# A two-layer graph network: the tables of the mean layers as three bf16 parts, four more bias rows in parts, and the squares of the keys ahead of the turned copies

## The chip, the cores and the metric

One core of a Trainium2 chip runs the whole program in one launch. The metric is the device time in microseconds; the kernel before takes 2964.01 us (median of three runs: 2966.97, 2964.01, 2955.48).

## The reference

There are 3125 nodes with 256 features and 50000 edges, sorted by destination; the destinations are drawn as the square of a uniform number, so low nodes have many edges and high ones few. Cut to what matters (all in float32):

```
xn = layernorm(x)
h1 = relu(mean(xn) @ W1l.T + b1l + xn @ W1r.T)      # mean: over the sources of a node's edges
h2 = relu(mean(h1) @ W2l.T + b2l + h1 @ W2r.T)
x  = x + mean(h2) @ W3l.T + b3l + h2 @ W3r.T + linear_attention(xn)
x  = x + half of the rows (by a router): (gelu(ln(x) @ w1 + b1) @ w2 + b2) * weight + ln(x)
xn = layernorm(x)
x  = x + graph_attention(xn, edges) + kv_mixer(xn)  # mixer: keys and values normed by head, b_qkv, b2
x  = x + experts(ln(x)) gated by softmax(ln(x) @ gW + gb), top 2 of 4, + shared MLP
```

## The kernel before, in words

The nodes lie in 25 blocks of 125 rows. Each engine has its own program; the order is written out by hand with semaphores.

**Setup.** The edges are loaded, turned, and cut into 98 groups of 4 tiles of 128 edges (`U` = 4). The first two blocks have the most edges, so a matrix of counts is made for them: VectorE writes one-hots of sources (line 768) and destinations (line 763), TensorE multiplies them (line 1487). Between the two counts VectorE normalises the rows of x into `h` (line 757, five groups of five blocks), and SP and ACT store each group to the DRAM table `tab[0]`, 1024 bytes a row (lines 439 and 1246). SP then loads the weights. At the end the counts are evacuated (line 775) and turned, the weights are turned, and three bias rows of the mean layers are cut into three bf16 parts each (lines 798 to 808) so that one bf16 matmul with ones adds them exactly. TensorE waits for this (`s_bias_parts`, line 1526).

**Three mean layers** (`LAYERS`). Blocks 0 and 1 are summed with the counts (line 1581, the matrix `adjr` is loaded by SP in five pieces, line 466). For blocks 2 to 24 the table is gathered: GpSimd issues an indirect DMA for each tile of 128 edges (line 606) into the ring `G`, 28 slots, 7 groups (`AHEAD`). It fetches 11 rounds of 7 groups a layer, more than the 71 that are used. SP waits for the tiles of a group and tells TensorE and GpSimd (line 473), after its adjacency loads in program order. VectorE makes a float32 one-hot of destinations for each tile (line 857), TensorE multiplies it with the gathered rows and a column of ones (line 1551). A zero matmul closes the block (line 1606). One block later come the mean (line 872), transposes (1561), the projections (1618 to 1621), in layer 0 also q, k, v (1630, 1632); ACT applies the relu (1322) and stores the row block into the next table (1324). In layer 2 VectorE norms the rows behind its one-hots (820 to 913).

**Feed-forward** (1665 to 1673; its bias is a float32 matmul with ones, 1669). **Key stage**: `rows_in`, `project`, `normed` for each block: VectorE normalises the row (998 to 1011), TensorE turns it (1705), ACT copies it twice (1356, 1357), TensorE projects it (1713, 1718, bias 1719), ACT squares keys and values (1361), VectorE reduces (1016), ACT takes the root (1363), VectorE scales (1022), GpSimd applies gain and offset (615, 617). **Mixer** (1765 to 1772, bias 1770). **Attention**: GpSimd gathers 1056 bytes a row (627) into the same buffer `G`. **Experts** at the end.

ACT's program in the key stage, before:

```
            with act.Fori(1, NB) as b:
                rows_in(b)        # root, then the two copies of the turned rows
                normed(b - 1)     # squares, then the root of their means
                table_rows(b)
```

## Time and profile before

| | |
|---|---|
| runs | 2966.97, 2964.01, 2955.48 us; median 2964.01 |
| profiled execution | 2970.97 us; its span 2969.0 us; mean granted clock 0.864 |
| TensorE matmul, VectorE, GpSimd, ACT busy | 2321.4, 1553.9, 1377.3, 385.1 us |
| DMA | 233.48 MB, of which GpSimd's queue 174.18 MB |
| gathers of the mean layers | 924, line 606 |

Times are in microseconds from the start of the span; the duration of one instruction is in ns where a row says so. An idle time in square brackets is that of the engine just before the instruction, with what ended it; "issue" means that nothing the profile shows was waited for. TensorE's matmuls are pipelined, so distances from start to start tell more than the duration of one.

### The profile page before, as it was taken

To read this page: it belongs to the slowest core of one execution; us is meant where nothing else is said; L and a number is where in the kernel's file an instruction comes from. 1 tells how busy PE (TensorE), PEld (TensorE's weight loads), DVE (VectorE), ACT (ScalarE), POOL (GpSimd) and SP (SyncE) were. 2 spreads that over 40 slices of the span, in tenths; PEclk is the share of its full clock that TensorE was granted. 3 is DMA by queue.
4 is the path that set the end of the run, shared out by engine and by line. 5 is a ranking of instruction groups with operands and counts; after the bars stand their busy time and mean duration, and the time that the engine had idled before them with its cause. 6 is when DMAs were issued, how large, how long until landed. Compare 5 with 4: busy or idle time off the path is not lost. (4 is left out here: it accounts for less than half of the span.)

```text
span 2969.0 us, 44675 instructions
## 1 busy us (share of the span) xinstructions
PE 2321.4 (78%) x8755; PEld 1563.6 (53%) x8756; DVE 1553.9 (52%) x4147; ACT 385.1 (13%) x964; POOL 1377.3 (46%) x1460
## 2 busy tenths in 40 slices
PE   5967788997778977777779987787666776765987
PEld 3635556665556765555555653444444444544444
DVE  6774344552334414555559526612566666665455
ACT  0000011120001111111112223321000000000222
POOL 0001777776777777775440003303777755440000
PEclk9978999998899999999989998877787777666898
DMA  1022333344333344333221010002555433330000
GB/s 50 0 81 88 117 110 111 113 117 130 111 110 114 114 133 133 109 103 89 71 65 22 5 35 19 19 3 65 128 128 130 122 95 90 79 85 5 12 16 16
DMA packets 131314, 233.48 MB, mean 79 GB/s; under 512 B 41234, under 2 KB 85154, under 8 KB 131028
## 3 DMA queue, kind: packets, MB, share of 16 engines
q0 software_dynamic: 63168, 174.18, 21.5%
q1 hardware_dynamic: 51278, 41.44, 4.5%
q10 hardware_dynamic: 16832, 17.46, 1.9%
q8 instruction: 14, 0.23, 0.0%
q14 instruction: 22, 0.18, 0.0%
HBM read 213.63 MB, written 19.36 MB: 78 GB/s over the span
## 5 line engine op out<-in xcount | busy, mean ns | idle before, releaser
L606 POOL DMA_INDIRECT G<-tab,idxc x924 | 883.1, 956 | 326.5 <-issue 262.3
L1551 PE MATMUL PS<-G,oh 128*125 x2232 | 602.0, 420 | 199.2 <-SPq L473 127.3
L1551 PEld LDWEIGHTS PS<-G,oh 128*125 128x125 f32 x2232 | 434.2, 204 | 337.2 <-issue 273.9
L857 DVE TENSOR_SCALAR oh<-iota,boff,dstf 128x125 f32<-128x125 f32 x1116 | 330.4, 362 | 469.3 <-PE PS L1551 393.1
L627 POOL DMA_INDIRECT G<-gtab,idx x392 | 405.9, 1035 | 315.7 <-issue 117.5
L1798 PE MATMUL PS<-bigq,oh 128*125 x976 | 364.1, 536 | 92.1 <-DVE oh L1118 91.6
L1798 PEld LDWEIGHTS PS<-bigq,oh 128*125 128x125 f32 x976 | 243.8, 262 | 154.2 <-issue 102.9
L1487 PE MATMUL PS<-G 128*125 128x512 bf16 (+1 forms) x812 | 172.3, 365 | 46.1 <-DVE G L768 44.7
L615 POOL TENSOR_TENSOR bigv<-bigv 125x512 f32<-125x512 f32 x25 | 35.5, 1421 | 322.3 <-DVE bigv L1022 322.3
L1487 PEld LDWEIGHTS PS<-G 128*125 x812 | 103.9, 140 | 114.7 <-issue 65.7
L1111 DVE TENSOR_TENSOR bigq<-G,bigq x122 | 150.0, 1230 | 25.6 <-issue 25.2
L768 DVE TENSOR_SCALAR G<-G 128x3126 bf16<-128x3126 f16 x116 | 120.0, 1036 | 39.3 <-PE PS L1487 39.2
L575 POOL MEMSET G<- 128x224 f32 x1 | 0.3, 284 | 232.8 <-PE PS L1498 232.8
L1091 DVE TENSOR_SCALAR bigq<-bigq,dcol (+1 forms) x122 | 44.7, 366 | 102.8 <-SPq L539 52.8
L1581 PE MATMUL PS<-bigx,wB 125*125 125x256 f32 x300 | 79.4, 429 | 22.5 <-DMA wB<-adj 12.3
L1786 PE MATMUL PS<-tabh,bigq 125*128 (+1 forms) x488 | 61.9, 188 | 44.6 <-DVE bigq L1091 42.1
L1786 PEld LDWEIGHTS PS<-tabh,bigq 125*128 (+1 forms) x488 | 41.6, 105 | 97.3 <-issue 74.4
L1118 DVE TENSOR_TENSOR oh<-iotab,dstf 128x250 f32 (+1 forms) x244 | 91.7, 412 | 1.1 <-PE PS L1798 0.5
L1618 PE MATMUL PS<-wA,rT 128*125 128x256 f32 x300 | 88.4, 419 | 3.0 <-ACT rT L1290 3.0
L1665 PE MATMUL PS<-bigk,wB 128*128 (+1 forms) x224 | 88.4, 553 | 1.2 <-ACT bigv L1305 0.9
L1673 PE MATMUL PS<-wB,G 128*125 128x256 f32 x400 | 88.2, 381 | 0.0
L1621 PE MATMUL PS<-wA,rT 128*125 128x256 f32 x300 | 85.4, 408 | 0.0
(373 smaller groups left out, 2918.6 us busy)
## 6 DMA issues: line engine op xcount, KB each, us to landing
G<-tab,idxc POOLq DMA_INDIRECT x924, 2.8
bigq<-drow SPq DMA_DIRECT2D x98, 125.0 KB
wB<-adj SPq DMA_DIRECT2D x25, 305.2 KB
G<-gtab,idx POOLq DMA_INDIRECT x392, 3.0
tab<-bigx ACTq DMA_DIRECT2D x50, 125.0 KB
xs<-in_x_dram ACTq DMA_DIRECT2D x25, 125.0 KB
gtab<-bigv SPq DMA_DIRECT2D x25, 125.0 KB
st<-gtab ACTq DMA_DIRECT2D x25, 125.0 KB
```

Source lines behind the costliest of these rows:

```text
L606: pool.indirect_dma_start(out=G[:, t, 0:D], out_offset=None, in_=tab[L][:, :], in_offset=bass.IndirectOffsetOnAxis(ap=idxc[:, t:t + 1], ax ...
L627: pool.indirect_dma_start(out=G[:, t % SLOTS, :], out_offset=None, in_=gtab[:, :], in_offset=bass.IndirectOffsetOnAxis(ap=idx[:, t:t + 1], ...
L768: dve.tensor_scalar(ohS[u % 2], siota, srcf[:, ds(q % NG * U + u, 1)], None, ALU.is_equal).then_inc(s_src_onehot, 1)
L857: dve.tensor_scalar(oh[:, u, :], iota[:, :], boff[:, ds(b, 1)], dstf[:, ds((q + base) % NG * U + u, 1)], ALU.add, ALU.is_equal).then_inc(s ...
L1111: dve.tensor_tensor(w[:, :, 0:D].rearrange("p u (h f) -> p u h f", h=4), G[:, ds(q % AHEAD * U, U), 0:D].rearrange("p u (h f) -> p u h f", ...
L1118: dve.tensor_tensor(oh[:, u:u + 2, :], iotab[:, ds(b % 2, 1), :].broadcast_to((128, 2, P)), dstf[:, ds(q % NG * U + u, 2)].rearrange("p (u ...
L1487: m = pe.matmul(B[k][0:P, 0:n], ohD[:, ds((q + b) % 2 * U + u, 1), :].rearrange("p a n -> p (a n)"), ohS[u % 2][:, 512 * k:512 * k + n], s ...
L1551: m = pe.matmul(sums_of(L, b), oh[:, u, :], G[:, ring(q, u), 0:D + 1].rearrange("p a d -> p (a d)"), start=first and u == 0, stop=False, s ...
L1618: pe.matmul(O, rT[:, 0, c * P:c * P + P], WrT[:, L, c, :], start=(c == 0), stop=False)
L1665: x = pe.matmul(B[m % 4][:, 0:n], w1[:, c, m * 128:m * 128 + 128], xlT[:, c, ds(g * TOK, n)], start=(c == 0), stop=(c == KC - 1))
L1786: m = pe.matmul(PS[:, ds(4 + n % 2, 1), 24 * u:24 * u + 24].rearrange("p a h -> p (a h)"), ohT[:, ds(n % 2, 1), u * ET:u * ET + ET].rearra ...
L1798: pe.matmul(S, oh[:, u, :], wh[:, ds(n % 2 * U + u, 1), :].rearrange("p a d -> p (a d)"), start=False, stop=False, skip_group_check=True). ...
```

## The change

The tables of the mean layers become bf16 with three parts a row (1536 bytes), whose sum is the float32 value. The ring has 5 groups (`AS`) instead of 7 and lies over the same memory as `G`; 15 rounds of 5 groups are fetched a layer. The one-hots are bf16, and a tile is three bf16 matmuls, the smallest part with the column of ones first. Table 0 is cut by ACT and GpSimd into `stages`, table 1 and 2 by ACT and VectorE (`split`), with the store one block later. The bias rows of the feed-forward, of the keys and values, of the mixer and of the gates are cut into parts as well and added with one bf16 matmul. In the key stage ACT makes the squares of the block before right after its first root. Some semaphores are merged (`s_setupT_out`, `s_edge_rows`, `s_kmax_mm`); this is left out below.

```diff
+AS = 5
+PITCH = 3 * D + 4
-        G = sb("G", [128, SLOTS, GR])
+        ring_ = sb("ring", [128, AS * U * PITCH // 2])
+        G = ring_[:, 0:SLOTS * GR].rearrange("p (s d) -> p s d", s=SLOTS)
+        Gs = ring_[:, :].bitcast(BF16).rearrange("p (s d) -> p s d", s=AS * U)
-        tab = [nc.dram_tensor(f"tab{k}", [N, D], F32, kind="Internal").ap() for k in range(3)]
+        tab = [nc.dram_tensor(f"tab{k}", [N, 3 * D], BF16, kind="Internal").ap() for k in range(3)]
         @block.sync
-            for g in range(0, 5, 2):
-                sp.wait_ge(s_normed, 5 * g + 5)
-                sp.dma_start(tabb[0][:, 5 * g:5 * g + 5, :], h[0:P, 5 * g:5 * g + 5, :]).then_inc(s_table0, 16)
+            for g in range(5):
+                sp.wait_ge(s_h_rests, 2 * g + 2)
+                sp.dma_start(tabb[0][:, 5 * g:5 * g + 5, :, :].rearrange("p r k d -> p r (k d)"), stages[g].rearrange("p r k d -> p r (k d)")).then_inc(s_table0, 16)
...
-                    for t in range(AHEAD):
+                    for t in range(AS):
         @block.gpsimd
+            for g in range(5):
+                if g:
+                    pool.wait_ge(s_h_rests, 2 * g)
+                pool.wait_ge(s_h_parts, 2 * g + 1)
+                pool.tensor_tensor(rests, h[0:P, 5 * g:5 * g + 5, :], stages[g][:, :, 0, :], ALU.subtract).then_inc(s_h_rests, 1)
+                pool.wait_ge(s_h_parts, 2 * g + 2)
+                pool.tensor_tensor(stages[g][:, :, 2, :], rests, stages[g][:, :, 1, :], ALU.subtract).then_inc(s_h_rests, 1)
...
-                indices(0, 4, 0)
+                indices(0, 3, 0)
-                    for g in range(AHEAD):
+                    for g in range(AS):
                         if g == 2:
-                            pool.wait_ge(s_landed[L], k * AHEAD + 1)
-                            indices(4, AHEAD, j + 2)
+                            pool.wait_ge(s_landed[L], k * AS + 1)
+                            indices(3, AS, j + 1)
-                        if g == AHEAD - 1:
-                            pool.wait_ge(s_landed[L], k * AHEAD + 4)
-                            indices(0, 4, j + 1)
+                        if g == AS - 1:
+                            pool.wait_ge(s_landed[L], k * AS + 3)
+                            indices(0, 3, j + 1)
-                            pool.indirect_dma_start(out=G[:, t, 0:D], out_offset=None, in_=tab[L][:, :],
+                            pool.indirect_dma_start(out=Gs[:, t, 0:3 * D], out_offset=None, in_=tab[L][:, :],
         @block.vector
                 dve.wait_ge(s_count_sum, b + 1)
+                if b == 1:
+                    dve.wait_ge(s_table0, 5 * 16)
...
+            def three_parts(to, b, width, n):
...
+            for k in range(4):
+                three_parts(blh[:, k, :], bl[:, k, :] if k < 3 else b2r[:, :], D, 7 * k)
...
-                        dve.tensor_scalar(oh[:, u, :], iota[:, :], boff[:, ds(b, 1)], dstf[:, ds((q + base) % NG * U + u, 1)], ALU.add, ALU.is_equal).then_inc(s_onehot[L], 1)
+                        dve.tensor_scalar(ohb[:, u, :], iota[:, :], boff[:, ds(b, 1)], dstf[:, ds((q + base) % NG * U + u, 1)], ALU.add, ALU.is_equal).then_inc(s_onehot[L], 1)
+                def split(b):
+                    n = (L * NB + b) * 3
+                    dve.wait_ge(s_relu, L * NB + b + 2)
+                    dve.tensor_tensor(xls, blk(x1_all, b), parts[:, 0, :], ALU.subtract).then_inc(s_parts, 1)
+                    dve.wait_ge(s_parts, n + 1)
+                    dve.tensor_copy(parts[:, 1, :], xls).then_inc(s_parts, 1)
+                    dve.wait_ge(s_parts, n + 2)
+                    dve.tensor_tensor(parts[:, 2, :], xls, parts[:, 1, :], ALU.subtract).then_inc(s_parts, 1)
                     if after and L < 2:
+                        split(b - 2)
                         follow(b - 2)
...
+            dve.wait_ge(s_prep, 8)
+            for k, (lo, b) in enumerate(((0, bkv[:, 0:D]), (D, bkv[:, D:2 * D]), (2 * D, b2m), (3 * D, gbr))):
+                three_parts(mbh[:, lo:lo + b.shape[1]], b, b.shape[1], 29 + 7 * k)
         @block.scalar
-            for g in range(1, 5, 2):
+            for g in range(5):
                 act.wait_ge(s_normed, 5 * g + 5)
-                act.dma_start(tabb[0][:, 5 * g:5 * g + 5, :], h[0:P, 5 * g:5 * g + 5, :]).then_inc(s_table0, 16)
+                act.activation(stages[g][:, :, 0, :], h[0:P, 5 * g:5 * g + 5, :], ACT.Copy).then_inc(s_h_parts, 1)
+                act.wait_ge(s_h_rests, 2 * g + 1)
+                act.activation(stages[g][:, :, 1, :], rests, ACT.Copy).then_inc(s_h_parts, 1)
...
                     if after:
+                        if L < 2:
+                            act.wait_ge(s_parts, (L * NB + t) * 3 + 3)
+                            act.dma_start(tab[L + 1][ds(t * P, P), :], parts.rearrange("p k d -> p (k d)")).then_inc(s_stored, 16)
...
-                            act.activation(blk(x1_all, t), psO[0:P, 0:D], ACT.Relu).then_inc(s_relu, 1)
-                            act.wait_ge(s_relu, L * NB + t + 2)
-                            act.dma_start(tab[L + 1][ds(t * P, P), :], blk(x1_all, t)).then_inc(s_stored, 16)
+                            act.activation(blk(x1_all, t), psO[0:P, 0:D], ACT.Relu)
+                            if L or not (isinstance(b, int) and b == 1):
+                                act.wait_ge(s_stored, (L * NB + t) * 16)
+                            act.activation(parts[:, 0, :], psO[0:P, 0:D], ACT.Relu).then_inc(s_relu, 1)
...
             with act.Fori(1, NB) as b:
-                rows_in(b)
+                row_devs(b)
+                squares(b - 1)
+                turned_rows(b)
                 normed(b - 1)
         @block.tensor
-                        m = pe.matmul(sums_of(L, b), oh[:, u, :], G[:, ring(q, u), 0:D + 1].rearrange("p a d -> p (a d)"),
-                                      start=first and u == 0, stop=False, skip_group_check=True)
+                        S = sums_of(L, b)
+                        row = lambda lo, hi: Gs[:, ring(q, u), lo:hi].rearrange("p a d -> p (a d)")
+                        pe.matmul(S, ohb[:, u, :], row(2 * D, 3 * D + 1), start=first and u == 0, stop=False, skip_group_check=True)
+                        for k in range(2):
+                            m = pe.matmul(S[:, 0:D], ohb[:, u, :], row(k * D, k * D + D), start=False, stop=False, skip_group_check=True)
...
-                    pe.matmul(B[4 + k][0:P, 0:D], ones[:, :], b2r[:, :], start=True, stop=False)
+                    pe.matmul(B[4 + k][0:P, 0:D], onesh[:, :], blh[:, 3, :], start=True, stop=False)
...
+            pe.wait_ge(s_bias_parts, 57)
...
-                pe.matmul(kv_of(b), ones[:, :], bkv, start=False, stop=True).then_inc(s_proj, 1)
+                pe.matmul(kv_of(b), onesh[:, :], mbh[:, 0:2 * D], start=False, stop=True).then_inc(s_proj, 1)
...
-                    pe.matmul(B[4 + k][0:P, 0:D], ones[:, :], b2m, start=True, stop=False)
+                    pe.matmul(B[4 + k][0:P, 0:D], onesh[:, :], mbh[:, 2 * D:3 * D], start=True, stop=False)
...
-                pe.matmul(psO[0:P, 0:4], ones[:, :], gbr, start=False, stop=True).then_inc(s_gates, 1)
+                pe.matmul(psO[0:P, 0:4], onesh[:, :], mbh[:, 3 * D:3 * D + 4], start=False, stop=True).then_inc(s_gates, 1)
```

`three_parts` is the loop of seven VectorE instructions that cut a bias row before (lines 798 to 808), made a function; in it a cast, a subtraction, a product, a cast, a subtraction and two scalar_tensor_tensors follow each other with waits.

## Rows read from the trace of the kernel before

**Rows 1.** The page's first part: busy time, share of the span, instructions.
```profile
PE 2321.4 (78%) x8755; PEld 1563.6 (53%) x8756; DVE 1553.9 (52%) x4147; ACT 385.1 (13%) x964; POOL 1377.3 (46%) x1460
```

**Rows 2.** Timeline of TensorE, line 1606: start, duration, instruction; blocks' closing matmuls.
```profile
296.44 0.32 PE L1606 MATMUL PS<-zrow 1*125 1x257 bf16 x1
...
656.24 0.32 PE L1606 MATMUL PS<-zrow 1*125 1x257 bf16 x1
699.73 0.32 PE L1606 MATMUL PS<-zrow 1*125 1x257 bf16 x1
...
1055.10 0.32 PE L1606 MATMUL PS<-zrow 1*125 1x257 bf16 x1
...
1234.17 0.32 PE L1606 MATMUL PS<-zrow 1*125 1x257 bf16 x1
...
1543.19 0.32 PE L1606 MATMUL PS<-zrow 1*125 1x257 bf16 x1
```

**Rows 3.** Gathers of both lines (ns min/median/max, first and last start), and POOL's timeline.
```profile
L606 POOL DMA_INDIRECT G<-tab,idxc x924: 942/946/1194, 243.2 to 1549.4; - x185
L627 POOL DMA_INDIRECT G<-gtab,idx x392: 942/946/1993, 2040.3 to 2662.3; - x196
296.91 0.19 POOL L585 COPY idxc<-idx 128x12 int32 x1 [43.84 <-SPq L473]
298.85 0.95 POOL L606 DMA_INDIRECT G<-tab,idxc  x1 [0.31 <-issue]
```

**Rows 4.** Timelines of SP and TensorE where layer 2 begins.
```profile
1082.10 3.02 SPq L466 DMA_DIRECT2D wB<-adj  x5
1087.31 6.02 PE L1581 MATMUL PS<-bigx,wB 125*125 125x256 f32 x20 [5.65 <-DMA wB<-adj]
```

**Rows 5.** Timelines of VectorE and TensorE in the counts; L757: last group of rows.
```profile
177.94 1.70 DVE L757 TENSOR_SCALAR bigx<-bigq,mv 125x256 f32<-125x256 f32 x5
122.14 1.04 DVE L768 TENSOR_SCALAR G<-G 128x3126 bf16<-128x3126 f16 x1 [0.54 <-PE PS L1487]
184.00 54.78 PE L1487 MATMUL PS<-G 128*125 128x512 bf16 x252 [27.27 <-DVE G L768]
```

**Rows 6.** Timelines of VectorE and POOL in the key stage.
```profile
1767.21 0.41 DVE L1009 TENSOR_SCALAR xls<-x1s,lst 125x256 f32<-125x256 f32 x1
1776.25 1.30 DVE L1009 TENSOR_SCALAR xls<-x1s,lst 125x256 f32<-125x256 f32 x1
1776.14 1.26 POOL L617 TENSOR_TENSOR bigv<-bigv 125x512 f32<-125x512 f32 x1
```

**Rows 7.** Timelines of VectorE (first bias row, start of the second) and TensorE.
```profile
256.80 0.27 DVE L798 CAST blh<-bl 3x256 bf16<-3x256 f32 x1
257.11 0.41 DVE L800 TENSOR_TENSOR ty<-bl,blh 3x256 f32<-3x256 f32 x1
259.49 0.28 DVE L798 CAST blh<-bl 3x256 bf16<-3x256 f32 x1
265.49 13.79 PE L1581 MATMUL PS<-bigx,wB 125*125 125x256 f32 x50 [9.33 <-PEq L1526]
```

**Rows 8.** Timeline of TensorE, sums of one late block of layer 2.
```profile
1514.05 3.41 PE L1551 MATMUL PS<-G,oh 128*125 x8 [3.58 <-DVE oh L857]
1520.26 3.89 PE L1551 MATMUL PS<-G,oh 128*125 x16
```

**Rows 9.** Groups of instructions by line: count, busy us, mean ns, idle before.
```profile
L1669 PE MATMUL PS<-b2r,ones 1*125 1x256 f32 x50 | 12.6, 388 | 0.0
L1770 PE MATMUL PS<-bigv,ones 1*125 1x256 f32 x50 | 20.6, 497 | 5.6 <-ACT bigq L1393 5.6
```

**Rows 10.** Line 1716, once a block (first and last start), and VectorE's timeline.
```profile
L1716 PEldq FUSED_REGOPS  x23: 42/42/42, 1778.9 to 1931.4; - x23
1779.25 0.69 DVE L1016 TENSOR_REDUCE bigv<-bigv 125x16 f32<-125x512 f32 x1 [1.24 <-ACT bigv L1361]
```

More of the change, by code:

```diff
@@ L100, in build @@
         qT = sb("qT", [128, KC * P])
-        ty = sb("ty", [P, D])
-        xs = sb("xs", [P, D])
-        x1s = sb("x1s", [P, D])
-        xls = sb("xls", [P, D])
+        scratch = sb("scratch", [P, 4 * D])
+        ty, xs, x1s, xls = [scratch[:, k * D:(k + 1) * D] for k in range(4)]
+        parts = scratch[:, 0:3 * D // 2].bitcast(BF16).rearrange("p (k d) -> p k d", k=3)
         lst = sb("lst", [P, 2, 10])
@@ L231, in build @@
         srcf = flat[:, 5192:5192 + NG * U]
+        stages = [t.bitcast(BF16).rearrange("p (r k d) -> p r k d", r=5, k=3) for t in (wB[0:P, 0:1920], wB[0:P, 1920:3840], bigk[0:P, 3125:5045], bigv[0:P, 0:1920], bigq[0:P, 0:1920])]
+        rests = bigk[0:P, 5045:5045 + 5 * D].rearrange("p (r d) -> p r d", r=5)
+        ohb = oh[:, :, :].rearrange("p u n -> p (u n)")[:, 0:U * P // 2].bitcast(BF16).rearrange("p (u n) -> p u n", u=U)
         counts = [bigk[0:P, k * N:k * N + N] for k in range(ND)]
@@ L284, in build @@
         s_relu = sem("s_relu")
+        s_parts = sem("s_parts")
+        s_h_parts = sem("s_h_parts")
+        s_h_rests = sem("s_h_rests")
         s_out_free = sem("s_out_free")
@@ L459, in _ @@
             sp.wait_ge(s_adj_kept, 32)
-            rounds = sp.value_load(turns[0:1, 3:4], min_val=1, max_val=NB * TURNS)
+            rounds = sp.value_load(turns[0:1, 3:4], min_val=1, max_val=NB * (NG // AS + 1))
             for L in LAYERS:
@@ L537, in _ @@
                     sp.wait_ge(s_dst_row, k * (AHEAD * 16) + (t * 16 + 16))
-                    sp.wait_ge(s_slots[1][t], rounds * 64 + (k * 64 + 64))
+                    sp.wait_ge(s_slots[1][t], rounds * 64 + (k * 64 + 64) if t < AS else k * 64 + 64)
                     sp.sem_inc(s_landed[3], 1)
@@ L790, in _ @@
                 W = (WlT if k < 3 else WrT)[:, k % 3, :, :]
-                dve.tensor_copy(W, B[6 + k % 2][:, :].rearrange("p (c o) -> p c o", c=KC)).then_inc(s_wT_out, 1)
-            n = 0
-            rest1, rest2, acc = [t[0:3, 0:D] for t in (ty, xs, xls)]
-            for k in range(3):
-                b, bh = bl[:, k, :], blh[:, k, :]
-                mid = x1s[0:3, 0:D // 2].bitcast(BF16)
-                dve.tensor_copy(bh, b).then_inc(s_bias_parts, 1)
+                dve.tensor_copy(W, B[6 + k % 2][:, :].rearrange("p (c o) -> p c o", c=KC)).then_inc(s_setupT_out, 1)
+            def three_parts(to, b, width, n):
+                rest1, rest2, acc = [t[0:3, 0:width] for t in (ty, xs, xls)]
+                mid = x1s[0:3, 0:D // 2].bitcast(BF16)[:, 0:width]
+                dve.tensor_copy(to, b).then_inc(s_bias_parts, 1)
                 dve.wait_ge(s_bias_parts, n + 1)
-                dve.tensor_tensor(rest1, b, bh, ALU.subtract).then_inc(s_bias_parts, 1)
-                dve.tensor_scalar(acc, bh, ident[0:3, 0:1], None, ALU.mult).then_inc(s_bias_parts, 1)
+                dve.tensor_tensor(rest1, b, to, ALU.subtract).then_inc(s_bias_parts, 1)
+                dve.tensor_scalar(acc, to, ident[0:3, 0:1], None, ALU.mult).then_inc(s_bias_parts, 1)
                 dve.wait_ge(s_bias_parts, n + 3)
@@ L1357, in rows_in, with squares, normed @@
                 act.activation(xT(b), two(psH), ACT.Copy).then_inc(s_ln2_T_out, 1)
-            def normed(b):
+            def squares(b):
                 act.wait_ge(s_proj, b * 2 + 2)
                 act.activation(sq, kv_of(b), ACT.Square).then_inc(s_kv_dev, 1)
+            def normed(b):
                 act.wait_ge(s_kv_normed, b * 3 + 5)
@@ L1372, in _ @@
             act.activation(actw[:, :], eps[0:P, :], ACT.Sqrt).then_inc(s_ln2_T_out, 1)
-            rows_in(0)
+            row_devs(0)
+            turned_rows(0)
             table_rows(0)
             with act.Fori(1, NB) as b:
-                rows_in(b)
+                row_devs(b)
+                squares(b - 1)
+                turned_rows(b)
                 normed(b - 1)
                 table_rows(b)
+            squares(NB - 1)
             normed(NB - 1)
@@ L1531, in _ @@
                         m = pe.transpose(psA[:, c * P:c * P + P], rm[:, c * 128:c * 128 + 128], ident[0:P, 0:P])
-                    m.then_inc(s_kmaxT, 1)
+                    m.then_inc(s_kmax_mm, 1)
                     pe.wait_ge(s_kmax, 3)
-                    pe.matmul(psA[0:P, 0:D], ones128[:, :], dg[:, :, :].rearrange("p c n -> p (c n)"), start=True, stop=True).then_inc(s_kmax_rows, 1)
+                    pe.matmul(psA[0:P, 0:D], ones128[:, :], dg[:, :, :].rearrange("p c n -> p (c n)"), start=True, stop=True).then_inc(s_kmax_mm, 1)
                     pe.matmul(psC[:, 0:D + KC], zrow[:, 0:128], zrow[:, 0:D + KC], start=True, stop=False, skip_group_check=True)
```

118 lines of the change are left out of this document (58 added, 60 removed).

## The prediction

> **What bounds the kernel now.** I read the busy totals first: no engine is full, TensorE leads with 78% and GpSimd has 46% [rows 1]. So the limit changes by stage, and I took the block ends next: the zero matmul that closes each block's sum [rows 2]. In layer 0 blocks 1 to 24 close between 296.4 and 656.2, in layer 1 between 699.7 and 1055.1. These two take 359.8 and 355.4 us although their work per block differs, which points to something both share: the gathers. A gather keeps GpSimd for 0.946 us and the next starts 0.30 us later [rows 3], so 1.25 us each. The 71 groups of edges from block 2 on are 284 gathers; 8 are issued ahead, and 276 x 1.25 = 345 us is the pace of a layer; the index copies between the rounds and the last block's own work, estimated at 10 us, bring it to layer 1's 355. Layer 0 is 4 us over that, because its late blocks give TensorE a little more than the 10 us that the gathers need. Layer 2 is different: its last 17 blocks close from 1234.2 to 1543.2, 18.2 us a block, while at most three groups a block would need 15 us. There VectorE and TensorE wait for each other: the sums of a block start 3.58 us after TensorE has run out of work, when the first one-hots arrive [rows 8].
>
> Two waits at the layer ends matter as well. GpSimd stops after two groups until SP reports a landing, and SP first has to prefetch the adjacency: 43.8 us in layer 0 [rows 3]. At the end of layer 1 it is the other way round: SP still counts the landings of unused groups (77 are fetched, 71 used), issues the last adjacency loads only at 1082.1, and TensorE stands for 5.65 us [rows 4] and then, at the next pieces, three times for about one, 8.7 us in all.
>
> **The change part by part.**
>
> *Setup, table 0 (cost).* Until now the table is stored straight from the normalised rows. Now ten POOL subtractions over 125x1280 and ten ACT copies stand in front of it, from the time that the first group of rows is normalised (about 172; the last ends at 179.6 [rows 5]). POOL needs 1.26 us for 125x512 [rows 6], so about 3.15 us for 1280 and 31 us for ten. That stretch is the second count, in which VectorE makes one-hots of 1.04 us, one per 1.45 us, with gaps of 0.3 to 0.54 us, and TensorE is the bound (54.8 us without a pause [rows 5]). The two engines don't run side by side on such work: the same VectorE instruction takes 0.41 us alone and 1.30 us when POOL's tensor_tensor is under way, and it ends just after POOL's [rows 6]. So each subtraction stops the one-hots for 3.15 us, of which the gaps absorb some 0.8 us. Two subtractions fall on the normalising (6 us), eight on the count: 8 x 2.4 = 19 us, plus some slow matmuls behind the stops: +26 us. Bounds: +5 if the gaps and buffers take most of it, +45 if each stop also drops TensorE to its lower clock for a few microseconds. The weight loads on SP queue behind the last table store; with the count ending later they still come before TensorE's turn, cost nothing, and are late by up to 10 us if POOL is starved instead (inside the bounds).
>
> *Bias rows in parts (cost).* One row costs seven VectorE instructions, from 256.80 to 259.49, 2.69 us, and TensorE waits 9.33 us for these [rows 7]. A fourth row there: +2.7. The four rows ahead of the key stage (three of width 256, one of width 4) stand between the centring of the biases and the first row block, with TensorE waiting behind them: 3 x 2.69 + 1.4 = +9.5.
>
> *Gathers.* 75 groups are fetched instead of 77, of 1536 bytes a row instead of 1024. The price of a gather on POOL for longer rows is not in the trace; the nearest row is the gather of 1056 bytes in the attention layer, with the same 942 to 946 ns as the 1024 [rows 3]. I take 0: POOL writes as many addresses as before. Bounds: nothing below (a row can't get cheaper by being longer), and above +0.1 us, 10% for 50% more bytes, which would be 60 us. The ring has 5 groups for 7. POOL may issue group j once group j-4 is begun, so TensorE can be some 11 us late before POOL stops, and its longest other work in a block is about 6 us in layer 0: nothing. In layer 2 the lead is not used up, since late blocks ask for less than POOL delivers: nothing.
>
> The two groups fewer bring the landings of layer 1 to an end 10 us earlier; SP then issues the adjacency loads as TensorE frees the pieces, and the 8.7 us of waiting go. GpSimd's own restart moves forward with it. Layer 2 starts 9 us sooner: -9.
>
> *Sums in bf16.* Now a tile is two passes of 257 columns: 3.89 us for 16 instructions, 0.243 us each, 0.486 a tile; behind the idle it takes 0.85 [rows 8]. A bf16 matmul of the count has 446 columns on average and takes 54.8/252 = 0.217 us [rows 5]; columns at 2.4 GHz make 0.186 of that, 0.03 is overhead, as it is in the float32 passes. Three of 256 columns: 3 x 0.138 = 0.41 us, at the lower clock 0.73. That is 0.3 us a group, 0.5 behind the idle. Layer 0 falls to the gather's pace, and the last group of layers 0 and 1 ends sooner: -5. In layer 2 the chain of a block holds the first group, half of the second, and any beyond the third: 0.65 us x 17 = -11. Bounds: 0, if the sequencer, which has three moving addresses to work out instead of one, needs 0.48 a tile; -25 at bare columns.
>
> The Trainium skill, "TensorE: Matmul & The Clock Gate", section Back-to-back issue gap, gives 262 cycles for 256 columns, 0.109 us at 2.4 GHz. By that a tile takes 0.33 us, the layers gain some 10 us more than by the rows, and the sum below would be about 2926; no row shows 256 columns in bf16 back to back.
>
> *Splitting the rows of layers 0 and 1.* VectorE gets two tensor_tensors and a cast a block, 0.41, 0.27 and 0.41 us as with the bias rows [rows 7], ACT one activation of 0.4; the store moves one block later. VectorE is half idle there and the gathers set the pace: nothing, except at the end of a layer, where the split stands in front of the softmax and of the next layer's first VectorE step: 2 x 1.2 = +2.4. ACT's wait for the earlier store is covered by the projections. A cast may hold a gather a moment: gathers of the attention layer, which run beside bf16 work, reach 1.99 us, those of these layers at most 1.19 [rows 3]. I take +4 (50 casts x 0.08); bounds 0 and 14 (50 x 0.28).
>
> The Trainium skill, "SBUF — State Buffer", section SBUF: two separate sides, says that while VectorE runs in its two-port mode GpSimd can't write the descriptors of its DMAs. By that rule every cast that meets a gather would delay it, which is the upper bound. The rows show a median of 946 ns with VectorE's one-hots beside all of them, which speaks for the small value.
>
> *Bias matmuls.* One bf16 matmul takes the place of two float32 passes. The feed-forward spends 12.6 us on 25 rows, the mixer 20.6 [rows 9], in stretches where TensorE has no pause between them. A bf16 row of 256 takes about 0.15 us (0.25 behind a change to float32): -8 and -11. Those in the key stage and the gates are not on the chain: 0.
>
> *Squares first.* A block of the key stage takes 6.93 us (22 steps from 1778.9 to 1931.4), and VectorE stands 1.24 us in each for the squares, which ACT makes only after two copies that wait for TensorE's transposes [rows 10]. The projection of the block before is finished by then, so the squares can be made before VectorE gets there. ACT's root then comes just after the copies, about when VectorE's reduction ends. 24 x 1.2 = -29. If that cover fails, the root waits for the second copy, 0.3 us a block.
>
> **The sum.** Gains 9 + 5 + 11 + 8 + 11 + 29 = 73; costs 26 + 2.7 + 9.5 + 2.4 + 4 = 44.6; together -28 us. The profiled execution took 2971.0 us (span 2969.0), 7 us above the median of the three runs, 2964.0. So 2943 by the profile's own time, and 2936 against the median, which I forecast.
>
> **The rivals.**
> *Dear setup.* If the stops cost 45 us, the sum is 2955. For it: VectorE's 0.89 us of loss [rows 6]; against: a gap after each one-hot. *Cheap setup.* If POOL slips into the gaps, or VectorE goes first and the tail is short, +5: 2915. *Sums don't get faster.* The change then doesn't do what it says: three matmuls cost as much as two passes, 2936 + 16 = 2952. For it: three moving addresses a tile; against: 0.03 us overhead in both kinds now. *Gathers pay for length* (slower). POOL is the bound of layers 0 and 1 and of the first third of layer 2, some 630 gathers. At 0.045 us more each the whole gain of 28 us is gone; at +0.1 the time is 2999. For it: the rows grow by half and land later; against: 942/946 ns at both lengths [rows 3].
>
> **How the numbers follow.** Forecast 0.44 (2920 to 2949), cheap setup 0.17, dear setup 0.16, sums unchanged 0.11, dear gathers 0.12. Runs of this kernel differ by up to 0.4%, so 0.5%, 15 us, is about what a measurement can tell: faster means below 2949, slower above 2979. The forecast and the cheap setup are faster, and about a fifth of the next two cases: 0.66. Slower are most of the dear gathers (0.10), and a dear setup together with unchanged sums (2971 and more, 0.04): 0.14. What is left, 0.2, lies within 0.5%. The range leaves out the extremes of the cheap setup and the dear gathers: 2900 to 2975.
>
> **What would show it.** In the new profile the second count should close near 265 instead of 239, with VectorE's one-hots waiting beside POOL's subtractions; the gathers should keep a median of 946 ns and layer 1 its 355 us; TensorE's wait for the adjacency near 1087 should be gone; layer 2's late blocks should take 17.5 us; the key stage 5.7 us a block; the stretch before it should be 9.5 us longer. The prediction is wrong if gathers exceed 1.0 us, if the count doesn't move, or if the key stage keeps 6.9.

## The result, and the profile after

The changed kernel took 2949.82, 2946.77, 2940.94, 2943.59 and 2949.95 us, median 2946.77; the kernel before, in five runs, 2965.86. The ratio is 0.9943 with a 95% interval of [0.9924, 0.9961]: faster by 0.6%. The profiled execution took 2949.8 us (span 2948.1), 21 us less than that of before. The forecast was 2936 us, -28 us against the kernel before; measured are -21 us between the profiled executions and -19 us between the medians. The time lies in the range that was given, but the parts of the sum are not the parts that were forecast. This table is made from the starts of the closing matmuls of the blocks, of the first matmul behind the feed-forward, of the projections of keys and values, and of the mixer's last products:

| stretch (us) | before | after | difference | predicted |
|---|---|---|---|---|
| start to the close of layer 0, block 1 | 296.4 | 311.2 | +14.8 | +28.7 |
| to the close of layer 1, block 1 | 403.3 | 410.8 | +7.5 | |
| layer 1, blocks 1 to 24 | 355.4 | 361.1 | +5.7 | +1.4 with the line above |
| to the close of layer 2, block 1 | 49.2 | 45.3 | -3.9 | -9 |
| layer 2, blocks 1 to 24 | 438.9 | 445.9 | +6.9 | -11 |
| to the end of the feed-forward | 213.6 | 204.4 | -9.2 | -8 |
| to the first projection of the key stage | 9.3 | 18.7 | +9.4 | +9.5 |
| first to last projection of the key stage | 168.5 | 140.5 | -28.0 | -29 |
| to the mixer's first product | 28.1 | 25.6 | -2.5 | 0 |
| mixer, first to last product | 78.3 | 54.9 | -23.4 | -11 |
| the rest | 928.1 | 929.9 | +1.8 | 0 |

The first five lines are the tables in bf16 with their ring of 5 groups, and the fourth bias row of the setup: they cost 31 us where 10 were expected. The next five are the bias rows and the squares: they gain 54 us where 38 were expected. Two errors of opposite sign made a good total.

The page's first part, the gathers (ns min/median/max, first and last start) and the closing matmuls of blocks 1 and 24 of the three layers, after:

```profile
PE 2269.8 (77%) x9771; PEld 1564.2 (53%) x9772; DVE 1646.5 (56%) x4332; ACT 412.8 (14%) x1024; POOL 1395.2 (47%) x1470
...
L620 POOL DMA_INDIRECT ring<-tab,idxc x900: 941/947/1202, 258.5 to 1580.5; - x180
```
```profile
311.20 0.32 PE L1654 MATMUL PS<-zrow 1*125 1x257 bf16 x1
...
680.24 0.32 PE L1654 MATMUL PS<-zrow 1*125 1x257 bf16 x1
...
722.02 0.32 PE L1654 MATMUL PS<-zrow 1*125 1x257 bf16 x1
...
1083.13 0.32 PE L1654 MATMUL PS<-zrow 1*125 1x257 bf16 x1
...
1128.38 0.32 PE L1654 MATMUL PS<-zrow 1*125 1x257 bf16 x1
...
1574.26 0.32 PE L1654 MATMUL PS<-zrow 1*125 1x257 bf16 x1
```

A gather of 1536 bytes keeps GpSimd as long as one of 1024 [rows 3]. But layer 0 now takes 369.0 us between these closes for 359.8 [rows 2], and layer 1 361.1 for 355.4.

**Setup.** Timelines of GpSimd (first two and last subtraction), VectorE and TensorE; start, duration, instruction, idle before:

```profile
173.64 2.89 POOL L585 TENSOR_TENSOR bigk<-bigx,wB 125x1280 f32<-125x1280 f32 x1 [166.11 <-ACT wB L1276]
177.91 2.62 POOL L587 TENSOR_TENSOR wB<-bigk,wB 125x1280 bf16<-125x1280 f32 x1 [1.38 <-ACT wB L1278]
...
206.62 2.87 POOL L587 TENSOR_TENSOR bigq<-bigk,bigq 125x1280 bf16<-125x1280 f32 x1 [1.38 <-ACT bigq L1278]
```
```profile
178.11 6.28 DVE L771 TENSOR_SCALAR bigx<-bigq,mv 125x256 f32<-125x256 f32 x5
...
191.24 8.47 DVE L782 TENSOR_SCALAR ring<-ring 128x3126 bf16<-128x3126 f16 x4
```
```profile
206.28 47.86 PE L1532 MATMUL PS<-ring 128*125 128x512 bf16 x224 [4.48 <-DVE ring L782]
254.07 1.53 PE L1543 MATMUL PS<-zrow 1*125 1x512 bf16 x7
```

Five normalisations that took 1.70 us [rows 5] take 6.28 beside two subtractions, four source one-hots take 8.47 us where one takes 1.04. After the last subtraction TensorE counts on without a pause, as before; the count closes at 254.1 for 238.8 (184.00 + 54.78, [rows 5]).

**Sums.** Timeline of TensorE in a late block of layer 0: the tiles of the first group, then tiles of the loop over the other groups and the first tile of the next one (line 1598 is a tile's first matmul, 1600 the other two):

```profile
627.09 0.27 PE L1598 MATMUL PS<-ring,oh 128*125 x1
627.20 0.38 PE L1600 MATMUL PS<-ring,oh 128*125 x2
627.42 0.27 PE L1598 MATMUL PS<-ring,oh 128*125 x1
...
630.08 0.32 PE L1598 MATMUL PS<-ring,oh 128*125 x1
630.24 0.41 PE L1600 MATMUL PS<-ring,oh 128*125 x2
630.57 0.32 PE L1598 MATMUL PS<-ring,oh 128*125 x1
630.72 0.43 PE L1600 MATMUL PS<-ring,oh 128*125 x2
631.61 0.32 PE L1598 MATMUL PS<-ring,oh 128*125 x1 [0.46 <-DVE oh L873]
```

In the first group a tile comes every 0.33 us, in the loop every 0.49, and 0.46 us of idle stand before a group: no better than the 0.486 of float32 [rows 8], and worse with the pause. The sequencer's part of these lines (PEldq; count, ns min/median/max, first and last start) shows what is new. First the sums of the kernel before, then the two lines of the changed kernel, line 1598 for the first group of the block above, and the branch of the loop over groups (line 1651):

```profile
L1551 PEldq FUSED_REGOPS  x1182: 55/60/171, 298.8 to 1542.1; - x197
```
```profile
L1598 PEldq FUSED_REGOPS  x1182: 64/69/135, 313.5 to 1573.6; - x197
...
L1600 PEldq FUSED_REGOPS  x2232: 37/46/57, 313.7 to 1573.9; - x186
...
L1598 PEldq FUSED_REGOPS  x5: 64/64/130, 624.7 to 626.4; - x5
...
L1651 PEldq COMPARE_BRANCH  x210: 76/208/227, 320.5 to 1574.1; - x105
```
```profile
630.37 1.28 DVE L873 TENSOR_SCALAR oh<-iota,boff,dstf 128x125 bf16<-128x125 f32 x4 [0.74 <-PE PS L1600]
```

There is one such operation before every matmul, three a tile, where the kernel before had one a tile. The addresses of the first group were worked out from 624.7 us on, the last of line 1598 at 626.4, before the group's first matmul at 627.09; in the loop they come between the matmuls. The pause before the next group stands at the loop's branch, which takes the sequencer 0.21 us. The trace puts the pause down to VectorE's one-hots, but these begin at 630.37, and the first of the four is done after 0.35 us, well before 631.61.

**Start of layer 2.** Timelines of SP and TensorE:

```profile
1103.01 9.22 SPq L473 DMA_DIRECT2D wB<-adj  x5
```
```profile
1117.33 2.42 PE L1629 MATMUL PS<-bigx,wB 125*125 125x256 f32 x10 [0.61 <-DMA wB<-adj]
1120.86 2.42 PE L1629 MATMUL PS<-bigx,wB 125*125 125x256 f32 x10 [1.10 <-DMA wB<-adj]
1125.39 2.42 PE L1629 MATMUL PS<-bigx,wB 125*125 125x256 f32 x10 [2.11 <-DMA wB<-adj]
```

SP issues the pieces in time now, so the 5.65 us [rows 4] are gone; but the pieces land slowly, and 3.8 us of waiting are left. Just before, TensorE waits longer for VectorE at the end of layer 1 (kernel before, then after):

```profile
1064.55 0.44 PE L1540 MATMUL PS<-ident,bd 128*128 128x128 f32 x2 [1.11 <-DVE bd L846]
```
```profile
1094.23 0.69 PE L1585 MATMUL PS<-ident,bd 128*128 128x128 f32 x2 [2.75 <-DVE bd L862]
```

VectorE splits the last block there (1091.98 to 1093.24) before it turns to `bd`.

**Key stage and mixer.** A line that comes once a block (first and last start; 1716 before), VectorE's reduction, which no longer waits, and the mixer's bias matmuls as a group (count, busy us, mean ns, idle before):

```profile
L1765 PEldq FUSED_REGOPS  x23: 42/42/42, 1808.2 to 1935.6; - x23
```
```profile
1829.67 0.68 DVE L1046 TENSOR_REDUCE bigv<-bigv 125x16 f32<-125x512 f32 x1
```
```profile
L1819 PE MATMUL PS<-wB,onesh 3*125 3x256 bf16 x25 | 7.9, 317 | 5.6 <-ACT bigq L1438 5.6
```

That is 5.8 us a block for 6.93 and no idle time where there were 1.24 us [rows 10]; the mixer's bias keeps TensorE busy for 7.9 us where it took 20.6 [rows 9]. That is 12.7 us, and the mixer gained 23.4.

### The profile page after: what moved, and what is told of

Read it like the earlier page. It is cut to its first block and busy times, and to the rows that moved or that the text cites. A ratio compares the mean times of both kernels' runs of the same rounds, so it can differ in the third digit from the quotient of the medians.

```text
span 2948.1 us, 49522 instructions
## 1 busy us (share of the span) xinstructions
PE 2269.8 (77%) x9771; PEld 1564.2 (53%) x9772; DVE 1646.5 (56%) x4332; ACT 412.8 (14%) x1024; POOL 1395.2 (47%) x1470
## 5 line engine op out<-in xcount | busy, mean ns | idle before, releaser
L620 POOL DMA_INDIRECT ring<-tab,idxc x900 | 865.2, 961 | 351.2 <-issue 317.7
L873 DVE TENSOR_SCALAR oh<-iota,boff,dstf 128x125 bf16<-128x125 f32 x1116 | 339.5, 362 | 427.5 <-PE PS L1600 371.4
L641 POOL DMA_INDIRECT ring<-gtab,idx x392 | 408.4, 1042 | 288.2 <-issue 116.1
L1598 PE MATMUL PS<-ring,oh 128*125 x1116 | 366.6, 328 | 202.8 <-DVE oh L873 107.0
L1600 PE MATMUL PS<-ring,oh 128*125 x2232 | 487.9, 307 | 0.0
L1598 PEld LDWEIGHTS PS<-ring,oh 128*125 128x125 bf16 x1116 | 161.5, 145 | 326.0 <-issue 258.2
L1600 PEld LDWEIGHTS PS<-ring,oh 128*125 128x125 bf16 x2232 | 313.2, 146 | 11.3 <-issue 6.9
L1532 PE MATMUL PS<-ring 128*125 128x512 bf16 (+1 forms) x812 | 172.6, 365 | 61.8 <-DVE ring L782 60.5
L1532 PEld LDWEIGHTS PS<-ring 128*125 x812 | 104.0, 140 | 130.6 <-issue 81.8
L1141 DVE TENSOR_TENSOR bigq<-ring,bigq x122 | 149.8, 1228 | 24.7 <-issue 24.6
L782 DVE TENSOR_SCALAR ring<-ring 128x3126 bf16<-128x3126 f16 x116 | 126.5, 1094 | 37.0 <-PE PS L1532 36.9
L1357 ACT ACTIVATE bigx<-PS 125x256 f32 (+1 forms) x50 | 19.2, 384 | 521.6 <-PE PS L1669 521.6
```

The costliest lines, as they stand in the source:

```text
L620: pool.indirect_dma_start(out=Gs[:, t, 0:3 * D], out_offset=None, in_=tab[L][:, :], in_offset=bass.IndirectOffsetOnAxis(ap=idxc[:, t:t + 1 ...
L641: pool.indirect_dma_start(out=G[:, t % SLOTS, :], out_offset=None, in_=gtab[:, :], in_offset=bass.IndirectOffsetOnAxis(ap=idx[:, t:t + 1], ...
L782: dve.tensor_scalar(ohS[u % 2], siota, srcf[:, ds(q % NG * U + u, 1)], None, ALU.is_equal).then_inc(s_src_onehot, 1)
L873: dve.tensor_scalar(ohb[:, u, :], iota[:, :], boff[:, ds(b, 1)], dstf[:, ds((q + base) % NG * U + u, 1)], ALU.add, ALU.is_equal).then_inc( ...
L1141: dve.tensor_tensor(w[:, :, 0:D].rearrange("p u (h f) -> p u h f", h=4), G[:, ds(q % AHEAD * U, U), 0:D].rearrange("p u (h f) -> p u h f", ...
L1532: m = pe.matmul(B[k][0:P, 0:n], ohD[:, ds((q + b) % 2 * U + u, 1), :].rearrange("p a n -> p (a n)"), ohS[u % 2][:, 512 * k:512 * k + n], s ...
```

## The experiments

**Squares alone.** The kernel before, with ACT's squares moved:

```diff
             with act.Fori(1, NB) as b:
-                rows_in(b)
+                row_devs(b)
+                squares(b - 1)
+                turned_rows(b)
                 normed(b - 1)
```

> The kernel before with the squares moved ahead and nothing else. Theory (the stages of the two traces add up): the key stage goes from 6.93 to 5.8 us a block, 25 us less, the mixer keeps its 78 us; 0.9916 of before. Rival (the mixer's gain beyond its bias row, some 12 us, is a clock that the quicker key stage hands on): 25 + 12 = 37 us less, 0.9875, with a mixer of about 66 us.

Measured: 2948.5 us, 0.9949 [0.9929, 0.9969]. The key stage takes 156.1 us from first to last projection: 12.4 less, and not the 25 that both theories had. The mixer takes 73.6. The timeline shows why; TensorE, ACT and VectorE around one block's end:

```profile
1847.68 1.12 PE L1727 MATMUL PS<-bigv,ones 1*125 1x512 f32 x2
1848.73 0.43 PE L1713 MATMUL PS<-ident,xls 125*128 125x125 f32 x2
...
1848.98 0.60 ACT L1363 ACTIVATE bigv<-PS 125x512 f32 x1 [2.74 <-PE PS L1727]
...
1849.61 0.69 DVE L1016 TENSOR_REDUCE bigv<-bigv 125x16 f32<-125x512 f32 x1 [1.62 <-ACT bigv L1363]
```

The squares now wait for the projection, which ends with the two float32 bias passes, 1.12 us. Where TensorE is late (here after products of 2.12 and 2.60 us for 1.15 and 1.88), ACT waits for them and VectorE for ACT. This is a new wait behind the one removed. TensorE is late where its clock is low. The windows of one slow block, of one quick block and of the whole stage (us; busy time and count of TensorE, weight loads, VectorE, ACT, GpSimd; granted clock, DMA share, GB/s) show it:

```profile
1813.44:1820.73 7.29, 6.65 (x18) 3.28 (x17) 4.75 (x11) 2.20 (x7) 2.73 (x3) 0.73 0.06 18
1832.97:1838.57 5.60, 4.80 (x18) 2.40 (x17) 4.44 (x10) 2.29 (x7) 2.70 (x2) 1.00 0.08 23
```
```profile
1762.26:1918.39 156.13, 136.54 (x385) 67.41 (x383) 105.09 (x213) 53.62 (x170) 64.30 (x48) 0.86 0.07 20
```

At a granted clock of 1.00 a block takes 5.6 to 5.9 us, as little as in the changed kernel.

**Bias rows alone.** The four more bias rows in parts, in the kernel before; of the edit, the mixer's line:

```diff
-                    pe.matmul(B[4 + k][0:P, 0:D], ones[:, :], b2m, start=True, stop=False)
+                    pe.matmul(B[4 + k][0:P, 0:D], onesh[:, :], mbh[:, 2 * D:3 * D], start=True, stop=False)
```

> The kernel before with the four more bias rows in parts and nothing else. Theory: feed-forward 9 us less, setup 2.7 more, the stretch before the key stage 7 more, the mixer 24 less (78 to 54, most of it at a granted clock of 1.0 where it was 0.81): 23 us less, 0.992. Rival (the mixer's extra gain belongs to the key stage): the mixer goes to 67, 11 us less in all, 0.996.

Measured: 2943.27 us, 0.9936 [0.9915, 0.9957]. Feed-forward 8.4 less, the stretch before the key stage 9.4 more, the mixer 54.9 us (23.4 less). The key stage alone changes little, 166.2 for 168.5: while the squares come late, its bias is hidden, as the prediction said. The theory stands, the rival falls.

**Rows and squares, tables as before.** Both edits together:

> The kernel before with the four bias rows in parts and the squares ahead, tables as they were (float32, 1024 bytes, ring of 7 groups). Theory (the bf16 tables cost the change 27 us): 25 + 23 = 48 us less than before, about 2917 us, 0.984, and faster than the changed kernel by some 29 us. Rival, the prediction's view that the bf16 sums and the earlier start of layer 2 pay for most of the setup: about 10 us faster than the changed kernel, 2936.

Measured: 2913.8 us, 0.9832 [0.9811, 0.9852], some 33 us faster than the changed kernel. The key stage takes 139.7 us, 28.8 less, where the single edits give 12.4 and 2.3: together they are worth 14 us more than apart. The tables in bf16 are a loss.

**Squares and the keys' bias row.** To place these 14 us: the squares ahead and, of the bias rows, only the two of keys and values:

```diff
-            for k, (lo, b) in enumerate(((0, bkv[:, 0:D]), (D, bkv[:, D:2 * D]), (2 * D, b2m), (3 * D, gbr))):
+            for k, (lo, b) in enumerate(((0, bkv[:, 0:D]), (D, bkv[:, D:2 * D]))):
```

> The kernel before with the squares ahead and, of the bias rows, only the two of keys and values in parts. Theory (with the squares ahead TensorE's two float32 bias passes, 1.3 us a block, come to stand in front of the squares): the key stage falls to 140 us from first to last projection, where the squares alone leave 156; the stretch before it is 5.4 us longer, the mixer stays between 69 and 78 us; 23 us less, 0.992. Rival (the 16 us come with the clock that the other rows leave behind): the key stage stays near 156 us, 7 us less in all, 0.9975.

Measured: 2935.95 us, 0.9917 [0.9886, 0.9947]; key stage 140.8 us, the mixer 68.7. The rival falls, and the theory has its number: 15 us of the key stage's gain hang on the row of keys and values. But its reason holds in part only. The window of the stage in this kernel:

```profile
1773.37:1914.22 140.85, 106.45 (x360) 57.44 (x359) 105.85 (x213) 53.57 (x170) 64.09 (x47) 0.95 0.07 22
```

At the full clock a block takes 5.6 to 5.9 us with the float32 row and 5.6 to 6.1 with the row in parts, so there the bias does not delay the block. The difference lies in the clock: with the float32 row TensorE is at 1.2 GHz for 41 of 156 us by the clock in the trace, with the row in parts for 15 of 141, and the float32 row delays the blocks that fall there (7.29 us at 0.73, for 5.9 at 0.79). Why the clock falls more often beside the float32 row is not shown.

**The mixer's bias row alone.** Only that row in parts, in the kernel before:

> The kernel before with only the mixer's bias row in parts. Theory: the mixer goes from 78 to about 54 us at a granted clock near 1.0; the stretch before the key stage is 2.7 us longer; 21 us less. Rival: the mixer takes about 67 us, at the clock it had; 8 us less.

Measured in one execution: 2954.83 us; the mixer takes 54.9 us. The mixer goes by groups of four blocks. The windows of two such groups of the kernel before and of one of this kernel:

```profile
1977.90:1988.89 10.99, 10.14 (x33) 5.34 (x33) 1.41 (x4) 2.64 (x4) 0.00 (x0) 1.00 0.00 0
1988.89:2004.77 15.88, 15.03 (x33) 7.61 (x33) 1.41 (x4) 2.64 (x4) 0.00 (x0) 0.68 0.00 0
```
```profile
1977.73:1987.22 9.49, 8.64 (x28) 4.70 (x29) 1.41 (x4) 2.63 (x4) 0.00 (x0) 1.00 0.00 0
```

With the float32 row a group takes 10.99 us at a granted clock of 1.00 and 15.88 at 0.68, when TensorE spends part of it at 1.2 GHz; with the row in parts it takes 9.5, always at 1.00. In the kernels with the float32 row the mixer took 78.3, 73.6, 68.7 and 68.7 us, with such a fall of the clock in three, two, one and one of its groups. Without the falls, at 4.7 to 4.9 us each, all four come to 63.8 us, an estimate from these rows. In the kernels with parts it took 54.9 us each time. So the row by itself gives 9 us, and the clock 5 to 14 us: 14 in the kernel before. What lets the clock fall is not shown.

**No subtractions.** The changed kernel without GpSimd's subtractions for table 0:

```diff
-                act.wait_ge(s_h_rests, 2 * g + 1)
-                act.activation(stages[g][:, :, 1, :], rests, ACT.Copy).then_inc(s_h_parts, 1)
+                for k in (1, 2):
+                    act.activation(stages[g][:, :, k, :], h[0:P, 5 * g:5 * g + 5, :], ACT.Copy).then_inc(s_h_parts, 1)
```

> The changed kernel without the ten GpSimd subtractions of table 0; ACT copies the normalised rows into all three parts instead, so the second and third part of table 0 are not the remainders. Theory (GpSimd's subtractions stop VectorE's one-hots): the second count closes near 240 as before, where it is 255.6 in the changed kernel, and the whole run is 15 us shorter, about 2933. Rival (ACT's copies, the wait for the table's stores or the longer stores make the setup longer): the second count is early, but layer 0 still starts near 297, or the count stays above 250.

Measured in one execution: 2933.24 us, 16.6 less than the changed kernel's profiled execution. (Beside this run and the three that follow, the kernel before took 2960.26 us in one execution; so of these four the stages tell more than the totals.) VectorE's last normalisations and TensorE's count:

```profile
178.84 1.70 DVE L764 TENSOR_SCALAR bigx<-bigq,mv 125x256 f32<-125x256 f32 x5
```
```profile
184.73 54.42 PE L1525 MATMUL PS<-ring 128*125 128x512 bf16 x252 [27.10 <-DVE ring L775]
```

The count runs through as before, block 1 of layer 0 closes at 296.54. All of the setup's cost is VectorE standing beside GpSimd; ACT's copies, the wait for the stores and the longer stores cost nothing.

**Fixed addresses.** The changed kernel with two of the three matmuls of a tile on a constant:

```diff
-                            m = pe.matmul(S[:, 0:D], ohb[:, u, :], row(k * D, k * D + D), start=False, stop=False, skip_group_check=True)
+                            m = pe.matmul(S[:, 0:D], ohb[:, u, :], ident.bitcast(BF16)[:, 0:D], start=False, stop=False, skip_group_check=True)
```

> The changed kernel, in which the second and third matmul of a tile read a constant at a fixed address instead of the gathered middle and high part, so these two parts are left out of the sums; the three matmuls have the sizes they had. Theory (TensorE's sequencer works out a moving address for each matmul, which sets 0.49 us a tile and 0.48 us at the start of a group): a tile takes about 0.33 us also in the loop over groups, the 0.48 us goes, late blocks of layer 0 take 10.4 us (the gathers' pace) for 11.65, layer 2 is 15 us shorter: about 25 us less in all, 2922. Rival 1 (VectorE's one-hots, which wait for the sums of the group before, set the group's start): tiles at 0.33, but the wait at a group's start stays or grows to 1 us and the time falls by under 8 us. Rival 2 (three bf16 matmuls of 256 columns simply take 0.49 us behind one another): nothing changes.

Measured in one execution: 2924.3 us, 25.5 less. Timeline of TensorE in a late block of layer 0, in the loop over groups:

```profile
617.40 0.32 PE L1598 MATMUL PS<-ring,oh 128*125 x1
617.56 0.38 PE L1600 MATMUL PS<-ident,oh 128*125 128x256 bf16 x2
617.78 0.27 PE L1598 MATMUL PS<-ring,oh 128*125 x1
...
619.10 0.32 PE L1598 MATMUL PS<-ring,oh 128*125 x1 [0.17 <-DVE oh L873]
```

Tiles come every 0.33 us in the loop too, and the pause before a group falls from 0.46 to 0.17 us. Late blocks of layer 0 take 10.2 us for 11.65, and layer 0 is back at 359.7 us. Layer 2 takes 426.3 us for 445.9. Layer 1 keeps its 360.6: it goes at the gathers' pace. The theory stands, both rivals fall. The first groups already read the ring at 0.33 us a tile, so it is not the reading of the ring that costs. Most of the 0.46 us before a group was the sequencer's, not the one-hots': these are the same here, and two address operations a tile are gone. In all, the idle time that the trace puts down to the one-hots falls from 107.0 to 81.7 us. The last 17 blocks of layer 2 take 17.3 us each, where they took 18.2 before and take 18.1 in the changed kernel.

**Ring of five.** The kernel before with 5 groups in 15 rounds:

```diff
-                    for g in range(AHEAD):
-                        j = k * AHEAD + g
+                    for g in range(AS):
+                        j = k * AS + g
```

> The kernel before with a ring of 5 groups in 15 rounds instead of 7 in 11, and nothing else. Theory (the shorter ring costs GpSimd two index copies per 20 gathers instead of 28 and a lead of 8 gathers where a layer starts): layers 0 and 1 some 3 us longer each, layer 2 begins 4 us sooner, its blocks 2 to 7 take 7 us more; 8 us more in all. Rival, the prediction: the ring costs nothing and layer 2 begins 9 us sooner; 9 us less.

Measured in one execution: 2954.47 us, against the profiled 2970.97 of before; 9.6 us of this are its mixer (68.7). Layer 0 takes 360.2, layer 1 355.8. Start of layer 2, SP and TensorE:

```profile
1068.09 8.18 SPq L467 DMA_DIRECT2D wB<-adj  x5
```
```profile
1084.15 2.42 PE L1582 MATMUL PS<-bigx,wB 125*125 125x256 f32 x10 [1.15 <-DMA wB<-adj]
1087.19 2.42 PE L1582 MATMUL PS<-bigx,wB 125*125 125x256 f32 x10 [0.61 <-DMA wB<-adj]
1090.18 0.32 PE L1607 MATMUL PS<-zrow 1*125 1x257 bf16 x1
```

From layer 1's last close to this one are 39.4 us for 49.2: 9.8 less, the prediction's 9. The end of layer 0 is shorter too (41.1 us for 43.5), and nothing is lost in layers 0 and 1, so that part of the expectation fell. Layer 2's blocks took 447.3 us for 438.9, which looked like the price of the shorter lead. In part it is: block 2, the first that is gathered, takes 28.3 us for 23.5, and TensorE waits 7.2 us for landings in it where it waited 4.1.

**Two parts.** The changed kernel with rows of 1024 bytes:

```diff
-                            pool.indirect_dma_start(out=Gs[:, t, 0:3 * D], out_offset=None, in_=tab[L][:, :],
+                            pool.indirect_dma_start(out=Gs[:, t, 0:2 * D], out_offset=None, in_=tab[L][:, :],
```

> The changed kernel with tables of two parts (1024 bytes a row); the third part is not stored and not gathered, the matmul on it reads ones, so the smallest parts are left out of the sums and all instructions stay. Theory (GpSimd's gathers don't pay for length): a gather keeps its 0.947 us, layer 1 its 361 us, and the time stays within 5 us of the changed kernel. Rival (longer rows slow the gathers or their landing): layer 1 goes back to 355 us or less, layer 0's and 2's waits for landings shrink, 15 us less in all.

Measured in one execution: 2937.86 us, 12 less than the changed kernel's profiled execution and 9 less than its median. The gathers' median is 946 ns. Layer 1 takes 358.4 for 361.1, and from its last close to the close of layer 2's block 1 it is 41.8 for 45.3. The rest lies in pieces of up to 4 us in stages with the same code. The theory holds for the gather, not for the whole: 6 us go with the longer rows, half of them where the adjacency lands beside them: TensorE's waits for it there are 1.1 us for 3.8. Two more kernels with rows of 1536 bytes (no subtractions, fixed addresses) took 48.3 and 47.9 us in that stretch.

**Rows, squares and the ring of five.** The best parts together:

> The kernel before with the four bias rows in parts, the squares ahead, and the ring of 5 groups, tables float32. Theory (the ring gives 10 us where layer 2 begins and takes 8 back in its blocks): 2911, the same as without it, 2914, within 5 us. Rival (the shorter fetch is a gain by itself, the 8 us are chance): 2904.

Measured: 2904.44 us, 0.9799 [0.9773, 0.9824]. The total is the rival's. Layer 2 begins 9.5 us sooner than in the kernel with rows and squares (39.35 us from close to close for 48.87), and its blocks 1 to 24 take 444.3 us for 443.6. Block 2 costs more again, 28.2 us; in the six kernels with the ring of seven groups it takes 23.5 to 25.5. So about 4 of the 8 us of the run before belong to the ring, and by the close of block 2 its gain is 5 us (67.5 us from layer 1's last close, for 71.4 to 73.7 in the six). The rest of the 8 us was chance: the six took 435.0 to 444.0 us for the very same layer 2. This version beats both kernels, by 61 us the kernel before and by 42 us the changed one.

## Why the prediction was right, and where it was not

The total was right within 7 us by the profiled executions and within 11 by the medians (2946.8 for 2936), by errors that cancel.

- **Setup:** the mechanism was right, the size was not: +15 for +26 (the bounds were +5 and +45). Five of the ten subtractions fell on the normalising instead of two, as that was slowed itself (its 25 instructions keep VectorE busy for 19.7 us where they took 8.5). The count began 8.5 us late, and TensorE then paused for 6.5 us in all while five subtractions ran, where 2.4 for each had been estimated. The subtractions took 2.5 to 3.3 us, as estimated. The Trainium skill, "SBUF — State Buffer", section SBUF: two separate sides, says that the port pair which VectorE and GpSimd share is held for a whole instruction. The trace agrees: the 6.28 us for five normalisations come from two of them, which took 2.57 and 2.81 us and ended 0.15 us after the subtractions beside them.
- **Sums in bf16:** this step failed. It put 0.41 us a tile and -16 us in the layers; measured are 0.33 in a first group, 0.49 in the loop, a pause of 0.46 us a group, and +9.2 us in layer 0. The rival "sums don't get faster" named the cause, three moving addresses, with a chance of 0.11, and bounded it at 0.48 a tile without the pause. So the step failed at the cost of a matmul of 256 columns in the loop. It took that price from the count, where one address operation stands before seven matmuls (116 for 812 in its line of the trace), and not before each of them. With fixed addresses layer 2 is 13 us shorter than before, near the forecast 11, and layer 0 as long as before. Layer 2's +6.9 in the changed kernel is another matter: its last 17 blocks take 18.1 us for 18.2, so the sums gave nothing, and the loss lies in its first gathered blocks, 3.9 us of it in block 2, where the shorter ring costs. The Trainium skill, "TensorE: Matmul & The Clock Gate", section Back-to-back issue gap, gives 262 cycles for 256 columns, by estimate 0.109 us at 2.4 GHz. The first groups agree with it (0.33 for three), the loop does not reach it.
- **Gathers:** a gather doesn't pay for its length: right. The shorter ring brings layer 2 forward: right, -9.8 alone at the close of block 1. That it costs nothing was wrong: 4 to 5 us go again in block 2, where the gathers are late. The changed kernel got only -3.9 at block 1, as the adjacency lands more slowly beside rows of 1536 bytes (3.4 us come back with two parts) and the split stands in front; that cover was not named. By the close of block 2 nothing is left of it (72.6 us in both kernels). Layer 1's +5.7 is only half explained: 0.4 are the ring's, 2.7 the longer rows', 2.6 stay open.
- **Splitting the rows:** between layers 0 and 1 lie 41.8 us for 43.5, but the ring of five alone has 41.1 there, so the split costs some 0.7; at the end of layer 1 TensorE waits 1.6 us longer for VectorE. Together these are the +2.4 that were forecast. The +4 for casts is not settled: the gathers' median is unchanged, but their mean in layers 0 and 1 is 962 ns for 955 or 956, about 2 us a layer over 300 gathers. With two parts it is 963, so this is not the length. The kernels without the split show 954 to 960 and those with it 958 to 964; what slows the gathers was not tried.
- **Bias rows:** feed-forward -9.2 for -8, the stretch before the key stage +9.4 for +9.5: right. The fourth row in the setup delays the close of block 0 by 2.7 us in the kernel with bias rows alone, as forecast, but not that of block 1 (294.8 for 296.4). The mixer gave -23.4 for -11: the row by itself gives 9, so its size was near, but the step took the clock as it was and left out that it changes.
- **Squares:** -28.0 for -29, right by luck. The step moved the squares ahead of a wait and took the clock as it was: the squares alone give 12 us, as TensorE is then late where its clock is low, for 41 us of the stage. "Those in the key stage and the gates are not on the chain: 0" is true while the squares come late (2.3 us alone), and for blocks at the full clock. The other 15 us came with the row of keys and values, which the prediction had put at 0, by the clock that it left higher.

Of the signs that were named, the gather's median, the key stage's 5.8 us a block and the stretch before it came; the count closed at 254.1 and not near 265, layer 1 left its 355 us, layer 2's late blocks took 18.1 and not 17.5, and the waits for the adjacency shrank but stayed.

## What to carry to other kernels

Here three matmuls of 256 columns took 0.33 us where their addresses were ready and 0.49 where the sequencer worked them out in the loop. So look for two paces of the same instruction, in a burst and in the loop, and count the address operations before each. Read the granted clock of a stage before and after an edit: here half or more of what two edits gave in the mixer and the key stage came with it. When a wait is taken away, cost the next one in line with the other edits made and unmade: two edits can be worth 12 and 2 us apart and 29 together. A sum that fits by its total proves none of its terms, so the stages should be compared one by one.

## What the runs showed that was not expected

- The pause before a group (0.46 us) is put down to VectorE's one-hots in the trace; it shrank to 0.17 when TensorE had two addresses fewer to work out, with the same one-hots.
- 25 float32 bias rows of one partition in the mixer went with a granted clock of 0.60 to 0.68 in one to three of its groups; with 25 bf16 rows in their place every group ran at 1.00. In the key stage, with the squares ahead, the clock is 0.86 with the float32 row and 0.95 with the row in parts.
- The same layer 2 code took 435.0 to 444.0 us in six kernels, so a single profile does not settle less than 9 us there.
